# Attention over a long context on one core: the order of copies and the loading of weights in the first steps

### What does this kernel compute?

```python
q = (layernorm(x) @ Wq).reshape(b, sq, H, HD) * (1.0 / np.sqrt(HD))
k = (ctx @ Wk).reshape(b, skv, H, HD)
v = (ctx @ Wv).reshape(b, skv, H, HD)
attn = jax.nn.softmax(jnp.einsum('bqhd,bkhd->bhqk', q, k), axis=-1)
x = x + jnp.einsum('bhqk,bkhd->bqhd', attn, v).reshape(b, sq, H * HD) @ Wo
...
```

### What does the change do?

Ten heads' Wq and Wk get places of their own: four as before, six in ring places of `bulk` and `nring` that hold no context yet; six later loads reuse places. Ahead of step 0 the split of the first context chunk and of the first queries is done in parts with semaphores of their own, in another order on ScalarE and VectorE. In steps 1 to 4 ScalarE's two copies of the first score products (`score_a`, `score_e`) are issued inside the step before, between its upper halves. VectorE's sum that the put-off value product waits for comes after the first of the probability sums instead of after the last. TensorE gets more products of the unit matrix (`seed`) while it would be waiting at the start. Declarations of semaphores are left out here.

```diff
-            return (i, 1) if i < 4 else ((i - 4) % 3, (i - 4) // 3 + 2)
+            return (i, 1) if i < 10 else ((0, 1, 2, 8, 9, 0)[i - 10], 2 + (i == 15))
...
-            return (acc[:, 0:2 * D], wst[:, :], acc[:, 6 * D:8 * D], acc[:, 14 * D:16 * D])[qk_place(i)[0]]
+            n = qk_place(i)[0]
+            if n >= 4:
+                at = ring_slot((n - 2) // 2) * SLOT // 2
+                return (bulk, nring)[n % 2][:, at:at + 2 * D]
+            return (acc[:, 0:2 * D], wst[:, :], acc[:, 6 * D:8 * D], acc[:, 14 * D:16 * D])[n]
...
+        def put_off(k):
+            return k < NP and STEPS[k][2] < WIN
...
             def load_qk(g):
-                if g >= 4:
-                    sp.wait_ge(qk_mm, g - 3 if g < 7 else g - 2)
+                if g >= 10:
+                    sp.wait_ge(qk_mm, (1, 2, 3, 9, 10, 11)[g - 10])
                 sp.dma_start(qk_slot(g), qk_d[Q_ORDER[g]]).then_inc(in_qk[qk_place(g)[0]], 16)
...
             load_ctx(0)
-            for g in range(2, 7):
+            for g in range(2, 6):
                 load_qk(g)
             load_ctx(1)
+            for g in range(6, 10):
+                load_qk(g)
...
             turn_n(0)
-            load_qk(7)
-            load_qk(8)
+            load_qk(10)
+            load_qk(11)
+            load_qk(12)
             for k in range(1, NS + 1):
...
                         load_ctx(c)
-                for g in (2 * k + 7, 2 * k + 8):
-                    if g < H:
-                        load_qk(g)
+                if k == 3:
+                    load_qk(13)
+                    load_qk(14)
+                elif k == 4:
+                    load_qk(15)
             sp.wait_ge(s4_done, NS)
...
+            def q_hi_blocks(ii, at, n, done):
+                act.wait_ge(q_even, ii + 1)
+                act.wait_ge(q_odd, ii + 1)
+                if at + n == 7:
+                    act.wait_ge(q_sum, 4 * (ii + 1))
+                nc.scalar.activation(q_part(STEPS[ii][0], 0, at, n), q_blocks(ii)[:, at * BLK:(at + n) * BLK], ACT.Copy).then_inc(done, 1)
             def q_hi_part(ii):
-                act.wait_ge(q_sum, 4 * (ii + 1))
-                nc.scalar.activation(q_part(STEPS[ii][0], 0, 0, 7), q_blocks(ii), ACT.Copy).then_inc(q_hi, 1)
+                q_hi_blocks(ii, 0, 7, q_hi)
+            def first_hi(at, n, done):
+                act.wait_ge(in_ctx, 64)
+                if at:
+                    act.wait_ge(t_sum, 4)
+                nc.scalar.activation(t_part(0, 0)[:, at * BLK:(at + n) * BLK], stage[:, at * BLK:(at + n) * BLK], ACT.Copy,
+                                     scale=CTX_SCALE).then_inc(done, 1)
...
                 act.wait_ge(t_sum, 4 * (c + 1))
-                if c >= RING:
+                if c < RING:
+                    act.wait_ge(qk_mm, (6, 8, H)[c - 1])
+                else:
                     turned(act, c - RING)
...
-            def step(k):
-                ii = k + 2
+            def score_a(k):
                 act.wait_ge(s1_done, k + 1)
...
+            def score_e(k):
                 act.wait_ge(s5_done, k + 1)
...
+            def early(k):
+                return 0 < k < NP and STEPS[k][2] < WIN
+            def step(k):
+                ii = k + 2
+                if not early(k):
+                    score_a(k)
+                    score_e(k)
                 act.wait_ge(s6_done, k + 1)
...
                 hi_part(k, V22, 3, 0)
+                if early(k + 1):
+                    score_a(k + 1)
                 hi_part(k, S1, 1, 1)
+                if early(k + 1):
+                    score_e(k + 1)
                 hi_part(k, S3, 1, 2)
...
+            first_hi(0, 3, ctx_hi0)
             q_copy(0)
+            first_hi(3, 4, ctx_hi)
             q_out(0)
-            split_hi(-1)
-            q_hi_part(0)
+            q_hi_blocks(0, 0, 3, q_hi0)
             q_copy(1)
+            q_hi_blocks(0, 3, 4, q_hi)
             q_out(1)
...
                 at, m = PIECES[n][0] * BLK, PIECES[n][1] * BLK
-                v.wait_ge(ctx_hi, c + 1)
+                if c == 0 and n == 0:
+                    v.wait_ge(ctx_hi0, 1)
+                else:
+                    v.wait_ge(ctx_hi, c + 1)
                 nc.vector.scalar_tensor_tensor(t_part(c, 1)[:, at:at + m], stage[:, at:at + m], CTX_SCALE,
...
                 prob_sum(k, 0)
+                if k >= LAG and put_off(k - LAG):
+                    value_sum_d(k - LAG)
                 split_lo(k, 1)
...
                 quant(k, 1)
-                if k >= LAG:
+                if k >= LAG and not put_off(k - LAG):
                     value_sum_d(k - LAG)
...
+            for n in range(3):
+                split_lo(-1, n)
             q_out(0)
             q_four_sums(0)
-            for n in range(3):
-                split_lo(-1, n)
-            q_lo_part(0)
+            v.wait_ge(q_hi0, 1)
+            nc.vector.tensor_tensor(q_part(STEPS[0][0], 1, 0, 3), q_blocks(0)[:, 0:3 * BLK], q_part(STEPS[0][0], 0, 0, 3),
+                                    ALU.subtract).then_inc(q_lo0, 1)
+            v.wait_ge(q_hi, 1)
+            nc.vector.tensor_tensor(q_part(STEPS[0][0], 1, 3, 4), q_blocks(0)[:, 3 * BLK:7 * BLK], q_part(STEPS[0][0], 0, 3, 4),
+                                    ALU.subtract).then_inc(q_lo, 1)
             q_out(1)
...
             pe.wait_ge(dve, 1)
-            for bank in (ps_t[:, 0:D], ps_b):
-                for c in range(KC):
-                    mm(bank[:, c * P:(c + 1) * P], identb[:, :], identb[:, :], start=(c == 0), stop=(c == KC - 1), skip_group_check=True)
+            def seed(n, bank):
+                for _ in range(n):
+                    for c in range(KC):
+                        mm(bank[:, c * P:(c + 1) * P], identb[:, :], identb[:, :], start=(c == 0), stop=(c == KC - 1),
+                           skip_group_check=True)
+            seed(1, ps_t[:, 0:D])
+            seed(6, ps_b)
             pe.wait_ge(ydone, 1)
             transposes(ps_s, y0, KC, ident).then_inc(ytp, 1)
+            seed(2, ps_b)
             pe.wait_ge(ytc, 1)
...
-            def put_off(k):
-                return k < NP and STEPS[k][2] < WIN
...
                 _, a, w = STEPS[k]
+                if k == 0:
+                    pe.wait_ge(q_lo0, 1)
                 if k < NP:
...
                 q_heads(ii)
+                seed(1, ps_b)
                 q_prime(2 * ii)
...
             for k in range(NS):
```

More of the change, by code:

```diff
@@ L266, in perceiver_layer @@
         in_const = sem("in_const")
-        in_qk = [sem(f"in_qk{k}") for k in range(4)]
+        in_qk = [sem(f"in_qk{k}") for k in range(10)]
         in_vo = [sem(f"in_vo{k}") for k in range(NVO)]
@@ L291, in perceiver_layer @@
         q_hi = sem("q_hi")
+        q_hi0 = sem("q_hi0")
+        q_lo0 = sem("q_lo0")
+        ctx_hi0 = sem("ctx_hi0")
         q_lo = sem("q_lo")
```

### What does the profiler show before the change?

The page is one execution under the profiler, slowest core; times in us unless marked ns, Lnnn a source line. Parts: engine busy times, 40 slices in busy tenths (PEclk is TensorE's granted clock), DMA queues, the critical chain, the costliest instruction groups (busy, mean ns, idle before and its releaser), DMA issues.

```text
span 2001.2 us, 46250 instructions
## 1 busy us (share of the span) xinstructions
PE 1944.2 (97%) x17334; PEld 1593.4 (80%) x17338; DVE 1606.9 (80%) x3444; ACT 1127.6 (56%) x2484; POOL 275.2 (14%) x465
## 2 busy tenths in 40 slices
PE   6899999999999999999999999999999999999896
PEld 5687987987887987977978977977978978877672
DVE  5788888888888888888888888888888888877736
ACT  4565666666656556556556565565565565655422
POOL 1011111111111111111111111111111111100001
PEclk8899999999999999999999999999999999999998
DMA  5678888887886887878878878887788787787470
GB/s 153 162 130 166 160 159 157 161 158 156 161 161 131 151 157 156 154 148 158 157 151 156 150 150 168 155 160 155 147 159 161 140 142 145 130 143 155 117 299 6
DMA packets 966944, 304.44 MB, mean 152 GB/s; under 512 B 893984, under 2 KB 952864, under 8 KB 965824
## 3 DMA queue, kind: packets, MB, share of 16 engines
q1 hardware_dynamic: 966720, 301.47, 76.6%
HBM read 72.16 MB, written 4.46 MB: 38 GB/s over the span
## 4 chain that ended last, share of the span: by engine, by line
PE 92%; DVE 5%; issue 1%; ACT 0%; DMA 0%; POOL 0%; SPq 0%; DVEq 0%; ACTq 0%; POOLq 0%
PE ps_v L1222 25%; PE ps_s L1207 25%; PE ps_t L1207 19%; PE ps_w L1222 19%; PE ps_v L1194 1%; PE ps_w L1181 1%; PE ps_v L1318 1%; DVE pp L887 1%; PE ps_t L1311 1%; PE ps_s L1161 0%; PE ps_s L1360 0%; DVE prob L882 0%; DVE bulk L835 0%; PE ps_v L1384 0%; DVE acc L896 0%
## 5 line engine op out<-in xcount | busy, mean ns | idle before, releaser
L1207 PE MATMUL ps_s<-bulk 128*128 128x128 f16 (+2 forms) x4752 | 583.0, 272 | 0.0
L1222 PE MATMUL ps_v<-nring,pt 128*128 128x256 f16 x4704 | 580.9, 273 | 1.6 <-ACT ps_w L651 0.9
L1222 PEld LDWEIGHTS ps_v<-nring,pt 128*128 128x128 f16 x4704 | 458.4, 98 | 62.1 <-DVE acc L806 2.6
L1207 PEld LDWEIGHTS ps_s<-bulk 128*128 128x128 f16 x4752 | 403.7, 98 | 111.9
L1207 PE MATMUL ps_t<-bulk 128*128 128x384 f16 (+2 forms) x3564 | 454.0, 272 | 13.9 <-ACT ps_t L665 8.4
L1222 PE MATMUL ps_w<-nring,pt 128*128 128x256 f16 x3528 | 451.9, 273 | 5.9 <-DVE ps_w L906 4.1
L887 DVE SCALAR_TENSOR_TENSOR pp<-prob,pp 128x384 f16<-128x384 f32 (+4 forms) x680 | 423.5, 690 | 0.0
L1207 PEld LDWEIGHTS ps_t<-bulk 128*128 128x128 f16 x3564 | 301.7, 98 | 106.6 <-ACT ps_t L665 9.5
L1222 PEld LDWEIGHTS ps_w<-nring,pt 128*128 128x128 f16 x3528 | 340.1, 98 | 54.8 <-DVE ps_w L906 6.4
L645 ACT ACTIVATE pp<-prob 128x384 f16<-128x384 f32 (+4 forms) x680 | 371.1, 624 | 7.8 <-DVE prob L882 6.8
L634 ACT ACTIVATE prob<-ps_s,nmax 128x768 f32<-128x768 f32 (+2 forms) x136 | 119.1, 876 | 431.1 <-DVE nmax L862 425.8
(11 more groups left out here) (187 smaller groups left out, 1400.8 us busy)
## 6 DMA issues: line engine op xcount, KB each, us to landing
stage<-in_ctx SPq DMA_DIRECT2D x196, 128.0 KB, 2.8
wst<-in_w SPq DMA_DIRECT2D x64, 256.0 KB, 3.1
bulk<-in_vo SPq DMA_DIRECT2D x16, 512.0 KB, 6.3
acc<-in_qk SPq DMA_DIRECT2D x11, 512.0 KB, 4.3
pt<-pp SPq DMA_TRANSPOSE x272, 5.6
tern_d<-wter SPq DMA_DIRECT2D x32, 128.0 KB, 2.9
bulk<-tern_d SPq DMA_DIRECT2D x2, 2048.0 KB, 20.3
nring<-in_aw SPq DMA_DIRECT2D x3, 1024.0 KB, 11.1
```

The costliest lines, as they stand in the source:

```text
L1207: ins = mm(out if n == 1 else out.rearrange("p (n m) -> p n m", m=P), q_part(e, qlo, a)[:, c * P:(c + 1) * P], t_moving(k, run, tlo, b, c) ...
L1222: ins = mm(dst, pt[:, tile:tile + P], n_part(c, clo, b), start=(first and n == 0 and plo == 0 and clo == 0), stop=(last and n == w - 1 and ...
```

### What were the times without the change?

| | |
|---|---|
| time, 3 runs | 2004.54 us median (2004.03 to 2004.93) |
| profiled execution | 2003.03 us, span 2001.2 us |
| busy share: TensorE / VectorE / ScalarE / GpSimd | 97% / 80% / 56% / 14% |
| TensorE, VectorE busy in 0 to 50 us | 30.5, 29.6 us |
| TensorE, VectorE busy in 50 to 60 us, granted clock 0.50 | 6.5, 3.0 us |
| TensorE, VectorE busy in 60 to 130 us | 61.8, 62.1 us |
| chain that ended last | TensorE 92%, VectorE 5% |

### What was predicted before the run?

TensorE was taken to bound the long middle, busy 1644.11 of 1650 us, so only the opening could gain; 2 + 2 + 4.7 + 2, about 11 us, gave 1993.5 us, range 1987 to 1999 us.

### Faster or slower?

The kernel needs nearly the same time, 0.25% less.

The change took 2000.07 us (1995.91 to 2003.68, 10 runs) against 2004.82 us (2002.55 to 2007.48): ratio 0.9975, 95% interval 0.9966 to 0.9985, so about 5 us less, not 11.

A forecast was written before the change was run, and what follows sets the result against it.

The forecast's parts named there:

- the start: Opening: more seeding products raise the clock earlier, split first halves let the second pair's queries go sooner; 2 us.
- ScalarE's early copies: Steps 1 and 2: most of TensorE's 8.4 us wait for copies goes; only some 2 us reach VectorE's subtraction.
- the ten early loads: Opening: VectorE's 4.73 us idle after its subtraction, from late weights and then slow TensorE work, goes almost whole; 4.7 us.
- VectorE's moved sum: Opening: put-off value products wait 3.5 us for VectorE's sum; made earlier, it gives back about 2 us.
- without gaps: After the opening: TensorE runs without gaps, so the whole gain of about 11 us is kept to the end.

### Why was the prediction right about the direction and wrong about the size?

The change was forecast faster, by 11 us, as 2 us for the start, 2 us for ScalarE's early copies, 4.7 us for the ten early loads and 2 us for VectorE's moved sum, "kept to the end because TensorE then runs without gaps". It is faster, by about 5 us (ratio 0.9975, 0.9966 to 0.9985), and at 2000.07 us outside the range of 1987 to 1999 us.

The main cause: the early loads and the start hold all of the gain, and the two moves inside the steps (ScalarE's copies, VectorE's sum), forecast at 4 us, brought nothing in the end and gave part of that gain back. With the loads alone the kernel took 1997.79 us, 6.9 us less than before; with loads and start, both moves taken back, 1997.22 us, 7.45 us less; the whole change, timed again, 1999.17 us, 5.0 us less. The intervals of these times overlap, so that the moves cost time is read from the traces. There VectorE starts the first maximum over the scores of step 8 (the marker below) 6.85, 7.85 and 4.63 us earlier than before, and from there on the distance stays within 0.2 us up to the last step, so in this the gain was kept. By these profiles the loads brought 6.85 us (forecast 4.7), the start 1.0 us (2) and the moves took 3.2 us (4 forecast as gain). The last figure is likely too large: the third profile is that of the slowest execution of its kernel, the first two are of the fastest, and the median times of the last two kernels lie 2.0 us apart. It was luck that the loads, forecast too small, made up for part of the rest.

- Loads, forecast 4.7 us. The mechanism was right: the wait of 3.5 us for a late head's weights goes, and with it 4.73 us of VectorE's idle time. The term was too small: with the loads alone the gain was 6.85 us, 6.1 us of it between the markers of steps 2 and 3 (12.30 instead of 18.41 us). The forecast counted only the first idle stretch of VectorE there; behind it TensorE's half clock went on (2.02 us for eight products that took 1.12 us afterwards), and VectorE waited 0.28 and 1.74 us more, of which 0.69 us is left.
- Start, forecast 2 us. The first query products did go from 2.07 us to 1.16 to 1.39 us, and step 0's marker came 1.2 to 2.6 us earlier in the six profiles with the new start. The spread is chance of TensorE's clock: the last sixteen products of the preparation, the same in all six, took 2.05 to 3.78 us. By step 8 about 1.0 us of the gain was left (7.85 against 6.85 us), in a profile that had the short 2.05 us.
- Early copies and moved sum, forecast 4 us together. This is the step that failed. TensorE's waits for them did go, from 8.4 and 3.5 us to 1.0 and 0.4 us. But VectorE set the pace there, and TensorE waited for VectorE's subtractions and value sums instead. Step 3 shows it best: it took 15.99 us with both moves and 15.99 us with neither, though TensorE waited 0.42 us for the sum in the one and 2.75 us in the other. At step 4 the kernel with both moves was 8.50 us ahead of before, the one without them 8.43 us. The one without them had 1.4 us of its lead from the chance at the start; counted from step 0, the moves had won 1.5 us by step 4 (51.7 against 53.2 us), but the kernel with the early loads alone, which has no moves either, took 51.9 us. So up to step 4 they brought between nothing and 1.5 us. From there they cost 3.3 us, in three steps that four kernels separate, with each move in or out (for the whole change its second profile is used):

| time from one step's first maximum to the next, us | before | neither move | copies moved | sum moved | both moved |
|---|---|---|---|---|---|
| step 4 to 5 | 13.48 | 14.06 | 15.74 | 13.93 | 15.36 |
| step 5 to 6 | 16.50 | 16.50 | 16.50 | 17.34 | 17.34 |
| step 6 to 7 | 14.51 | 14.51 | 14.51 | 15.65 | 15.66 |

Steps 5 and 6 go by the sum alone. Moved up, it stands in VectorE's queue before TensorE has finished the product that it needs; VectorE stops 0.76 and 1.16 us in front of it, and the probability sums behind it wait too. That costs 0.84 and 1.15 us. Step 4 goes by the copies: with both moves TensorE's query products ran partly at half clock (two groups of eight in 2.08 and 1.63 us, against 1.16 and 1.06 us with neither), and VectorE waited 1.98 us for what follows them, against 0.54 us. With the copies alone moved, the second group took 1.75 us and VectorE waited 1.85 us. That the clock fell because the early copies lengthened TensorE's pause is inferred: the pauses right ahead of these products were 3.73 us (both moves), 2.26 us (copies alone), 2.13 us (sum alone, no loss) and 1.39 us (neither).

- "Without gaps" was wrong as well. TensorE's waits for other engines in the first 145 us, without the one for the unit matrix at the very start, come to 23.1 us with both moves and 20.7 us without them.

What stays open: whether a full clock in step 4 alone would win back its 1.3 us, and how much of the 1.5 us up to step 4 the moves earned. Additional products put into the pause of step 4 left 1.94 us of it, and the clock fell nonetheless; the time did not change (1999.61 against 1999.17 us).

The Trainium skill ("TensorE: Matmul & The Clock Gate", section "What's actually happening") says that the clock is set by how busy TensorE has been recently. The traces agree in this: the same eight query products took 2.08 us behind a pause of 3.73 us and 1.16 us behind one of 1.39 us. The length of the last pause alone does not tell it, though: behind 2.53 us the same score products of step 6 took 2.10 us in one profile of the change and 1.16 us in the other.

### What carries over to other kernels?

A wait that is large in the list is worth removing only if the engine that it delays is the one that sets the pace behind it: here the waits for copies and for the sum were large, VectorE set the pace, and removing them gained at most 1.5 of the 4 us forecast and nothing in the end, while the wait for late weights had made VectorE itself idle and was worth more than its length. An instruction that is moved up in an engine's fixed order is paid for wherever its input is not ready yet, so the move has to be checked in every step it touches, not in the one where it helps. And a part of the kernel in which the clock falls in one execution and not in the next needs more than one profile: here the same sixteen products took 2.05 or 3.5 us behind the same wait, and that hid what an edit was worth.

### What was not expected of the hardware?

One kernel's times spread over 5 to 8 us (1995.91 to 2003.68 us for the change), and part of that lies at the very end. From the last step's first maximum to the end took 127.2 to 127.8 us in three profiles and 129.6 to 130.6 us in five; in the long ones the first eight products of the feed-forward part ran at half clock, in one of them only partly (2.82 us). That makes up 1.6 of the 2.8 us by which the repeated change lies behind the kernel with both moves taken back; an earlier group had run slow as well (5.40 instead of 3.70 us). The timeline of the repeated change, and then of the kernel with both moves taken back:

```profile
1952.57 5.40 PE L1461 MATMUL ps_w<-nring,acc 128*128 128x512 f32 x8 [0.69 <-ACT acc L789]
...
1965.78 0.40 PE L1222 MATMUL ps_v<-identb,acc 128*128 128x128 bf16 x4 [1.76 <-DVE acc L1140]
1966.86 3.49 PE L1483 MATMUL ps_s<-bulk,prob 128*128 128x512 bf16 x8 [0.69 <-ACT prob L795]
```

```profile
1949.80 3.70 PE L1459 MATMUL ps_w<-nring,acc 128*128 128x512 f32 x8 [0.69 <-ACT acc L789]
...
1961.31 0.40 PE L1220 MATMUL ps_v<-identb,acc 128*128 128x128 bf16 x4 [1.77 <-DVE acc L1138]
1962.40 1.90 PE L1481 MATMUL ps_s<-bulk,prob 128*128 128x512 bf16 x8 [0.69 <-ACT prob L795]
```

The two waits ahead of them are the same in both, 1.76 or 1.77 us and 0.69 us, so they alone do not decide; what does was not tried. All three profiles with the short end are of kernels without the two moves, and all five with the long end have at least one; but these moves act in the first steps only, and no run tells whether this is more than chance.
